# Causal attention: half of the transposed-score masks added by VectorE instead of TensorE

## The chip, the cores and the metric

The kernel runs on one core of a Trainium2 chip. One launch computes a whole stack of layers. The time is that of the device in microseconds (us), from one execution; a change is judged by the ratio of the medians of runs before and after. The engines of the core work in parallel, each through its own queue in order, and wait for one another by semaphores: TensorE (PE, matrix products into the banks), VectorE (DVE), ScalarE (ACT), GpSimd (POOL) and SyncE (SP, which starts DMAs).

## The reference

Four pairs of layers act on x of shape (16, 256, 128). The change touches only the last attention: 16 heads of 8 dimensions, a causal mask and a linear bias by distance.

```python
slopes = 2.0 ** (-8.0 / num_heads * (jnp.arange(num_heads) + 1.0))
bias = slopes[:, None, None] * dgrid[None, :, :]          # dgrid = key position - query position
alibi = jnp.where(dgrid[None, :, :] > 0, -jnp.inf, bias)  # later keys are masked
scores = jnp.einsum("bhqd,bhkd->bhqk", q, k) * scale + alibi
attn = jax.nn.softmax(scores, axis=-1)
ctx = jnp.einsum("bhqk,bhkd->bhqd", attn, v)
out = jnp.einsum("ble,fe->blf", ctx, w_out)
```

A last layer behind it (three products, a bias, tanh) is woven into the same loops, one unit of two sequences at a time.

## The kernel before

The last stage runs over 128 slots. Slot n is one pair of heads (8 pairs) of one sequence (16 sequences, S). For each slot TensorE computes the scores twice.

- `scores_a(n)`: scores with queries on the partitions, for the row maxima. Two products of the identity with the mask (L2288) open the sums in two banks, four score products (L2294) add to them. VectorE's `maximum(n)` (L2440) reduces them. GpSimd's `split` cuts the maxima of a sequence into three bf16 parts, TensorE's `maxima` turns them (L2348), ScalarE's `turn_maxima` copies them (L2565), and two DMAs on ScalarE's queue put them as further rows into the stacked queries.
- `scores_b(n)`: scores with keys on the partitions, the maxima already subtracted through those rows. Two mask products (L2306) open the sums, four score products (L2312) follow; the mask covers columns 0 to 255 of each of two banks. ScalarE's `exps(n)` (L2559) takes the exponential to SBUF, and TensorE's `values` (L2330) multiplies four slots of them by the values.

All engines run the same slot loop, `for s in range(-LEAD, SLOTS + END)`, written out by hand on each engine. In slot s TensorE computes B(s) and A(s + 14). Other steps hang on the slot number modulo 8 or 16, and the prediction uses that number:

- 1: `turn` ahead of B, `values` behind A (also 5, 9, 13). GpSimd's `split` stands in 1 and 9.
- 3 and 11: `maxima` ahead of B. In 3 the q/k projections `qk` (L2274) behind A.
- 4 and 12: `turn_context` (L2359) ahead of B, which needs `turn_maxima` of the same slot; that stands on ScalarE behind `exps` of slot 3 or 11. VectorE's `rest` in 4.
- 6 and 14: `turn_back`; 7 and 15: ScalarE's `context_back` (L2587) and TensorE's `project` (L2372).
- VectorE: `residual` in 0 and 8, `last_stats` in 9, `last_normal` in 11 (it waits for GpSimd's rsqrt, L2635, which stands behind `split`), `z_stats` in 12, `z_normal` in 14, `last_bias` in 15. All of them stand ahead of `maximum` of the slot.

Scores live in three homes of two banks each (0, 4, 6), given out in turn to B, A and a few other products (`turns`, `z_claim`, L2236). A product may begin in a home when the work that read what was there three turns ago is done: `z_max` for an A, `z_exp` for a B. So A(s + 15), in slot s + 1, takes the home of B(s) and waits for its exponential.

The mask for B is a bf16 constant of 256 columns, 0 or -1e30. `z_const` counts eight loads of constant rows into the stacked operands; TensorE waits for it once, at the head of the loop (L2397).

Of the kernel before, what the change touches and what calls it, by code (L numbers as in the profile page):

```python
# [23 lines left out]
ALU = mybir.AluOpType  # L24
# [3 lines left out]
P = 128  # L28
C = 128
SEQ = 256  # L30
# [43 lines left out]
def build(nc, x_in, packs, mapping_in, mapping_columns, z_rows, x_out, where):  # L74

    with ExitStack() as ctx:
# [6 lines left out]
        def sem(name):  # L83
            return ctx.enter_context(nc.semaphore(name))
# [53 lines left out]
        half = sb("half", [P, TU])  # L138
# [1956 lines left out]
        if "L3_both" in LAYERS:  # L2095
# [25 lines left out]
            z_ident = w("z_ident").bitcast(BF16)  # L2121
            z_mask = [w("z_mask_a").bitcast(BF16), w("z_mask_b").bitcast(BF16)]
            z_dram = [nc.dram_tensor(f"z_dram{x}", [UNITS, PARTS, UB, P, SEQ], BF16, kind="Internal").ap() for x in "qk"]
            z_ready, z_const = sem("z_ready"), sem("z_const")
            z_qk, z_vp, z_sa, z_sb = sem("z_qk"), sem("z_vp"), sem("z_sa"), sem("z_sb")
            z_hi, z_sub, z_mid, z_lo, z_vd = sem("z_hi"), sem("z_sub"), sem("z_mid"), sem("z_lo"), sem("z_vd")
            z_max, z_exp, z_mstep, z_mm, z_mc = sem("z_max"), sem("z_exp"), sem("z_mstep"), sem("z_mm"), sem("z_mc")
# [13 lines left out]
            for s in range(-LEAD, SLOTS + END):  # L2141
# [10 lines left out]
                if s >= 30 and s % 16 == 14:  # L2152
                    turns.append(("F", (s - 30) // 16))
            turn_of = {t: n for n, t in enumerate(turns)}

            def z_ln(u):
                return UNITS * z_l + (u if u < 4 else 2 * u - 3)
# [43 lines left out]
            def z_dma(sp):  # L2201
                l = z_l
                for p in range(2):
                    sp.wait_ge(x_done, freed(UNITS * l + p))
                    for half in range(2):
                        at = half * HALF + STACK
                        q, k = (m[p].rearrange("p b u t -> p (b u t)").bitcast(F32) for m in (z_qS, z_kS))
                        sp.dma_start(q[at:at + 3, :], z_rows[3 * half:3 * half + 3, :]).then_inc(z_const, 16)
                        sp.dma_start(k[at:at + 6, :], z_rows[6:12, :]).then_inc(z_const, 16)
                for u in range(UNITS):  # L2210
                    p = u % 2
                    sp.wait_ge(z_hi, u + 1)
# [43 lines left out]
            def z_pe(pe, l):  # L2256
# [24 lines left out]
                def scores_a(n):  # L2281
                    S, d, k = n // DUOS, n % DUOS, z_home("A", n)
                    p, b = S // 2 % 2, S % 2
                    if d == 0:
                        pe.wait_ge(z_got[S % 4], GET * (S // 4 + 1))
                    z_claim(pe, "A", n)
                    for r in range(2):
                        pe.matmul(BANK[:, k + r, P:P + SEQ], z_ident, z_mask[0], start=True, stop=False,  # L2288
                                  skip_group_check=True)
                    for t in (1, 0):  # L2290
                        for r in range(2):
                            rows = slice(r * HALF, r * HALF + ROWS_A)
                            at = 0 if t else SEQ
                            last = pe.matmul(BANK[:, k + r, at:at + (t + 1) * P], z_qS[p][rows, b, d, t * P:(t + 1) * P],  # L2294
                                             z_kS[p][rows, b, d, 0:(t + 1) * P], start=False, stop=True,
                                             skip_group_check=True)
                    last.then_inc(z_sa, 1)

                def scores_b(n):
                    S, d, k = n // DUOS, n % DUOS, z_home("B", n)  # L2300
                    p, b = S // 2 % 2, S % 2
                    if d == 0:
                        pe.wait_ge(z_mgot[S % 2], 32 * (S // 2 + 1))
                    z_claim(pe, "B", n)
                    for r in range(2):
                        pe.matmul(BANK[:, k + r, 0:SEQ], z_ident, z_mask[1], start=True, stop=False,  # L2306
                                  skip_group_check=True)
                    for t in (1, 0):
                        for r in range(2):
                            rows = slice(r * HALF, r * HALF + ROWS_B)  # L2310
                            at = 0 if t else P
                            last = pe.matmul(BANK[:, k + r, at:P if t else P + SEQ], z_kS[p][rows, b, d, t * P:(t + 1) * P],  # L2312
                                             z_qS[p][rows, b, d, t * P:SEQ], start=False, stop=True,
                                             skip_group_check=True)
                    last.then_inc(z_sb, 1)

# [77 lines left out]
                turn(1)  # L2394
                vals(0)
                qk(1)
                pe.wait_ge(z_const, 16 * 8)  # L2397
                for s in range(-LEAD, SLOTS + END):
                    if s >= 0 and s % 16 == 1 and s // 16 + 2 < UNITS:
                        turn(s // 16 + 2)  # L2400
# [23 lines left out]
            def z_dve(dve, l):  # L2424
# [9 lines left out]
                def maximum(n):  # L2434
                    S, d, k = n // DUOS, n % DUOS, z_home("A", n)
                    if d == 0 and S >= 2:
# [3 lines left out]
                    dve.tensor_reduce(z_mx[S % 2][:, d, :, :],  # L2440
                                      BANK[:, k:k + 2, 0:P + SEQ].rearrange("p r (m c) -> p r m c", m=3),
                                      AX.X, ALU.max).then_inc(z_max, 1)

                def join(S):
                    mx = z_mx[S % 2].rearrange("p u h m -> p h u m")
# [55 lines left out]
                for s in range(-LEAD, SLOTS + END):  # L2501
# [15 lines left out]
                        scale((s - 13) // 8)  # L2517
                    if s % 8 == 2 and 0 <= (s + 6) // 8 < BATCH:
                        join((s + 6) // 8)
                    if s + LEAD < ALL:  # L2520
                        maximum(s + LEAD)

            def z_act(act, l):
# [30 lines left out]
                def exps(n):  # L2554
                    k = z_home("B", n)
                    if n >= RING_E:
                        act.wait_ge(z_pv, (n - RING_E) // 4 + 1)
                    act.wait_ge(z_sb, n + 1)
                    act.activation(z_e[:, n % RING_E, :, :], BANK[:, k:k + 2, 0:P + SEQ], ACT.Exp).then_inc(z_exp, 1)  # L2559

                def turn_maxima(S):
# [345 lines left out]
```

## Time and profile before

| what | us |
|---|---|
| median of 3 runs (1097.32 to 1115.15) | 1109.66 |
| the profiled execution, whole | 1109.61 |
| its span, first to last instruction | 1107.8 |
| first and last start of the B mask products in it | 795.9 and 1083.6 |
| VectorE busy over the span | 635.0 |
| ScalarE busy over the span | 456.1 |
| mean granted clock of TensorE, of full speed | 0.852 |

In rows in order of time the first number is the start in us from the span's start, the second how long the instruction or merged run took, then engine, line, operation, what it writes and reads, its count, and in brackets how long the engine had been idle and what released it. "issue" is a wait that the profile ascribes to nothing.

### The profile page before, as it was taken

To read this page: it belongs to the slowest core of one execution; us is meant where nothing else is said; L and a number is where in the kernel's file an instruction comes from. 1 tells how busy PE (TensorE), PEld (TensorE's weight loads), DVE (VectorE), ACT (ScalarE), POOL (GpSimd) and SP (SyncE) were. 2 spreads that over 40 slices of the span, in tenths; PEclk is the share of its full clock that TensorE was granted. 3 is DMA by queue.
4 is the path that set the end of the run, shared out by engine and by line. 5 is a ranking of instruction groups with operands and counts; after the bars stand their busy time and mean duration, and the time that the engine had idled before them with its cause. 6 is when DMAs were issued, how large, how long until landed. Compare 5 with 4: busy or idle time off the path is not lost.

```text
span 1107.8 us, 18757 instructions
## 1 busy us (share of the span) xinstructions
PE 863.2 (78%) x6874; PEld 530.1 (48%) x6874; DVE 635.0 (57%) x1964; ACT 456.1 (41%) x788; POOL 345.6 (31%) x457
## 2 busy tenths in 40 slices
PE   4788888876778239999888879852688898989983
PEld 2344444455555126777777754421244444444442
DVE  3554565454375846466666568861655666565531
ACT  2565566832224106534111117621145545554451
POOL 2011112505344733435444336651111212121111
PEclk8888898989877659789888779986589989999986
DMA  9200000012311000000000000001222122212100
GB/s 356 71 1 1 1 1 11 28 51 82 99 52 34 22 3 1 1 1 1 1 1 1 1 1 1 1 11 58 90 78 71 55 65 79 66 58 66 73 11 20
DMA packets 41174, 44.92 MB, mean 41 GB/s; under 512 B 3412, under 2 KB 34260, under 8 KB 40660
## 3 DMA queue, kind: packets, MB, share of 16 engines
q1 hardware_dynamic: 38168, 39.09, 10.8%
q0 software_dynamic: 2048, 4.20, 1.3%
q8 instruction: 57, 0.93, 0.4%
q10 hardware_dynamic: 864, 0.39, 0.1%
q14 instruction: 37, 0.30, 0.1%
HBM read 26.76 MB, written 16.52 MB: 39 GB/s over the span
## 4 chain that ended last, share of the span: by engine, by line
PE 48%; DVE 21%; POOL 11%; issue 7%; ACT 6%; DMA 4%; SPq 2%; POOLq 0%; ACTq 0%; DVEq 0%
PE BANK L2330 3%; PE BANK L216 3%; PE BANK L308 3%; DVE shared L2440 2%; PE BANK L2306 2%; DVE xn L196 2%; PE BANK L2312 2%; PE BANK L2288 2%; PE BANK L1659 2%; SPq L2234 2%; DVE arena L382 2%; PE BANK L2294 2%; POOL f_in L923 2%; PE BANK L1042 2%; PE BANK L1052 2%
## 5 line engine op out<-in xcount | busy, mean ns | idle before, releaser
L2440 DVE TENSOR_REDUCE shared<-BANK 128x6 f32<-128x768 f32 x128 | 121.8, 953 | 106.8 <-PE BANK L2294 106.7
L360 ACT ACTIVATE shared<-BANK 128x1024 f32<-128x1024 f32 x128 | 125.3, 1025 | 89.1 <-PE BANK L291 88.7
L2559 ACT ACTIVATE z_mem<-BANK 128x768 f32<-128x768 f32 x128 | 103.3, 810 | 100.0 <-PE BANK L2312 99.2
L2288 PE MATMUL BANK<-W 128*128 128x256 bf16 x256 | 54.7, 299 | 30.2 <-issue 23.0
L308 PE MATMUL BANK<-shared,arena 128*32 128x256 f32 x1024 | 75.4, 416 | 0.2 <-ACT shared L360 0.2
L2306 PE MATMUL BANK<-W 128*128 128x256 bf16 x256 | 52.3, 288 | 8.8 <-DVE tmp L2430 6.8
L2656 POOL COPY shared<-shared 128x16 f32<-128x16 f32 x16 | 3.6, 228 | 175.9 <-DVE shared L2440 175.9
L291 PE MATMUL BANK<-arena 32*128 32x256 bf16 x512 | 49.6, 289 | 10.1 <-ACT shared L360 7.2
L2330 PE MATMUL BANK<-z_mem,W 128*32 128x256 f32 (+1 forms) x1024 | 51.1, 343 | 1.0 <-ACT z_mem L2559 1.0
L2294 PE MATMUL BANK<-arena 51*128 51x256 bf16 (+1 forms) x512 | 46.8, 265 | 0.0
L2054 ACT ACTIVATE arena<-BANK,arena 128x128 f32<-128x128 f32 x128 | 35.6, 370 | 26.0 <-PE BANK L1999 21.9
L891 ACT ACTIVATE arena<-BANK 128x256 f32<-128x256 f32 x46 | 17.7, 384 | 68.5 <-PE BANK L750 68.5
L196 DVE SCALAR_TENSOR_TENSOR xn<-X,mv,rstd 128x128 f32<-128x128 f32 x72 | 43.6, 664 | 3.1 <-POOL rstd L170 3.1
L2312 PE MATMUL BANK<-arena 54*128 54x128 bf16 (+1 forms) x512 | 44.9, 255 | 0.0
L1135 DVE SCALAR_TENSOR_TENSOR arena<-BANK,W,arena 128x510 f32<-128x510 f32 (+2 forms) x48 | 33.2, 739 | 17.3 <-ACT arena L1080 17.1
L308 PEld LDWEIGHTS BANK<-shared,arena 128*32 128x32 f32 x1024 | 28.3, 115 | 29.0 <-issue 16.9
L937 POOL DMA_INDIRECT z_mem<-f_out,f_pos x32 | 32.8, 1025 | 27.7 <-DMA f_out<-arena 19.1
L2288 PEld LDWEIGHTS BANK<-W 128*128 128x128 bf16 x256 | 14.9, 99 | 54.0 <-issue 41.3
L291 PEld LDWEIGHTS BANK<-arena 32*128 32x128 bf16 x512 | 16.1, 94 | 50.7 <-ACT shared L360 25.8
L923 POOL DMA_INDIRECT f_in<-z_mem,f_pos x32 | 31.4, 980 | 28.8 <-DVE z_mem L661 19.7
L2025 DVE SCALAR_TENSOR_TENSOR arena<-BANK,arena 128x128 f32<-128x128 f32 x96 | 33.4, 348 | 9.7 <-ACT arena L2054 7.4
L2330 PEld LDWEIGHTS BANK<-z_mem,W 128*32 128x32 f32 x1024 | 29.8, 114 | 19.0 <-issue 7.2
(322 smaller groups left out, 1986.9 us busy)
## 6 DMA issues: line engine op xcount, KB each, us to landing
z_dramq<-arena SPq DMA_DIRECT2D x16, 192.0 KB, 2.4
z_dramk<-arena SPq DMA_DIRECT2D x16, 192.0 KB, 2.6
arena<-z_dramq SPq DMA_DIRECT2D x32, 96.0 KB
arena<-z_dramk SPq DMA_DIRECT2D x32, 96.0 KB
f_in<-f_none SPq DMA_DIRECT2D x2, 1472.0 KB, 23.1
arena<-f_in SPq DMA_DIRECT2D x10, 256.0 KB, 3.6
f_out<-arena SPq DMA_DIRECT2D x10, 256.0 KB, 2.4
W<-w_dram SPq DMA_DIRECT2D x1, 2291.5 KB, 11.1
```

The costliest lines, as they stand in the source:

```text
L196: last = dve.scalar_tensor_tensor(xn[p][:, t, :], X[:, u * TU + t, :], mv[p][:, t, 0:1], rstd[p][:, t:t + 1].broadcast_to([P, C]), ALU.sub ...
L291: last = pe.matmul(BANK[:, 2 * (n % 2) + r, k * SEQ:(k + 1) * SEQ], a_ks[p][32 * g:32 * g + 32, j, b * SEQ + k * P:b * SEQ + (k + 1) * P], ...
L308: last = pe.matmul(BANK[32 * strip:32 * strip + 32, 4 + p, b * SEQ:(b + 1) * SEQ], a_v[p][:, at:at + WIN], a_w[(2 * m + q) % RING_W][:, r, ...
L360: act.activation(a_w[n % RING_W].rearrange("p r k s -> p (r k s)"), BANK[:, 2 * (n % 2):2 * (n % 2) + 2, :].rearrange("p b s -> p (b s)"), ...
L923: pool.indirect_dma_start(f_in[g], bass.IndirectOffsetOnAxis(ap=f_pos[:, n:n + 1], axis=0), f_xn[:, n, :], None).then_inc(f_sc[g], 16)
L2288: pe.matmul(BANK[:, k + r, P:P + SEQ], z_ident, z_mask[0], start=True, stop=False, skip_group_check=True)
L2294: last = pe.matmul(BANK[:, k + r, at:at + (t + 1) * P], z_qS[p][rows, b, d, t * P:(t + 1) * P], z_kS[p][rows, b, d, 0:(t + 1) * P], start= ...
L2306: pe.matmul(BANK[:, k + r, 0:SEQ], z_ident, z_mask[1], start=True, stop=False, skip_group_check=True)
L2312: last = pe.matmul(BANK[:, k + r, at:P if t else P + SEQ], z_kS[p][rows, b, d, t * P:(t + 1) * P], z_qS[p][rows, b, d, t * P:SEQ], start=F ...
L2330: last = pe.matmul(BANK[32 * j:32 * j + 32, SUMS, hb * SEQ + t * P:(hb + 1) * SEQ], z_v[p][:, at, 16 * r:16 * r + 32], z_e[:, n % RING_E, ...
L2440: dve.tensor_reduce(z_mx[S % 2][:, d, :, :], BANK[:, k:k + 2, 0:P + SEQ].rearrange("p r (m c) -> p r m c", m=3), AX.X, ALU.max).then_inc(z ...
L2559: act.activation(z_e[:, n % RING_E, :, :], BANK[:, k:k + 2, 0:P + SEQ], ACT.Exp).then_inc(z_exp, 1)
```

## The change

In slots whose number modulo 8 is 1, 3, 6 or 7 the two mask products of B are left out, and the first score products open the sums. VectorE gets a new step `cut` there, which waits for the score products, adds the mask to columns 0 to 255 of both banks in place and signals `z_cut`; ScalarE's exponential of these slots waits for `z_cut` instead of `z_sb`. `cut` stands on VectorE ahead of `maximum` and behind the other steps of its slot. The wait for the constant rows at the loop's head goes: their loads now count on the semaphores of the first q/k loads.

```diff
+            CUTS = (1, 3, 6, 7)
+            def z_cuts(n):
+                return len(CUTS) * (n // 8) + sum(k <= n % 8 for k in CUTS)
...
-                        sp.dma_start(q[at:at + 3, :], z_rows[3 * half:3 * half + 3, :]).then_inc(z_const, 16)
-                        sp.dma_start(k[at:at + 6, :], z_rows[6:12, :]).then_inc(z_const, 16)
+                        sp.dma_start(q[at:at + 3, :], z_rows[3 * half:3 * half + 3, :]).then_inc(z_got[2 * p], 16)
+                        sp.dma_start(k[at:at + 6, :], z_rows[6:12, :]).then_inc(z_got[2 * p], 16)
...
-                        pe.wait_ge(z_got[S % 4], GET * (S // 4 + 1))
+                        pe.wait_ge(z_got[S % 4], GET * (S // 4 + 1) + (16 * 4 if S % 2 == 0 else 0))
...
-                    for r in range(2):
-                        pe.matmul(BANK[:, k + r, 0:SEQ], z_ident, z_mask[1], start=True, stop=False,
-                                  skip_group_check=True)
+                    masked = n % 8 not in CUTS
+                    if masked:
+                        for r in range(2):
+                            pe.matmul(BANK[:, k + r, 0:SEQ], z_ident, z_mask[1], start=True, stop=False,
+                                      skip_group_check=True)
...
-                                             z_qS[p][rows, b, d, t * P:SEQ], start=False, stop=True,
+                                             z_qS[p][rows, b, d, t * P:SEQ], start=not masked, stop=True,
...
-                pe.wait_ge(z_const, 16 * 8)
...
+                def cut(n):
+                    k = z_home("B", n)
+                    dve.wait_ge(z_sb, n + 1)
+                    dve.tensor_tensor(BANK[:, k:k + 2, 0:SEQ], BANK[:, k:k + 2, 0:SEQ],
+                                      z_mask[1].unsqueeze(1).broadcast_to([P, 2, SEQ]), ALU.add).then_inc(z_cut, 1)
...
+                    if 0 <= s < SLOTS and s % 8 in CUTS:
+                        cut(s)
                     if s + LEAD < ALL:
                         maximum(s + LEAD)
...
-                    act.wait_ge(z_sb, n + 1)
+                    if n % 8 in CUTS:
+                        act.wait_ge(z_cut, z_cuts(n))
+                    else:
+                        act.wait_ge(z_sb, n + 1)
```

On VectorE, slots 8 to 11 of the first block that has `last_stats` and `last_normal`; the program of before (L2468 is the residual, L2440 a maximum, L2473 and L2477 the statistics, L2449 `join`, L2485 `last_normal`):

```order
L2468 TENSOR_TENSOR X<-X,BANK 128x256 [waits z_pr]
L2440 TENSOR_REDUCE shared<-BANK 128x6 [waits z_sa]
L2473 BN_STATS t_stats<-X 128x6 [waits z_res]
L2473 BN_STATS t_stats<-X 128x6 x3
L2477 BN_AGGR t_mv<-t_stats 128x2 [waits ln_stats]
L2477 BN_AGGR t_mv<-t_stats 128x2 x3
L2440 TENSOR_REDUCE shared<-BANK 128x6 [waits z_sa]
L2449 TENSOR_TENSOR shared<-shared 128x16 [waits z_mstep,z_max]
L2440 TENSOR_REDUCE shared<-BANK 128x6 [waits z_sa,z_join,z_mstep]
L2485 SCALAR_TENSOR_TENSOR shared<-X,t_mv,t_rstd 128x128 [waits ln_rstd]
L2485 SCALAR_TENSOR_TENSOR shared<-X,t_mv,t_rstd 128x128 x3
L2440 TENSOR_REDUCE shared<-BANK 128x6 [waits z_sa]
```

The same place of the changed program, from the statistics on (line numbers are higher by 6 to 12; L2453 is `cut`):

```order
L2485 BN_STATS t_stats<-X 128x6 [waits z_res]
L2485 BN_STATS t_stats<-X 128x6 x3
L2489 BN_AGGR t_mv<-t_stats 128x2 [waits ln_stats]
L2489 BN_AGGR t_mv<-t_stats 128x2 x3
L2453 TENSOR_TENSOR BANK<-BANK,W 128x2x256 [waits z_sb]
L2446 TENSOR_REDUCE shared<-BANK 128x6 [waits z_sa]
L2461 TENSOR_TENSOR shared<-shared 128x16 [waits z_mstep,z_max]
L2446 TENSOR_REDUCE shared<-BANK 128x6 [waits z_sa,z_join,z_mstep]
L2497 SCALAR_TENSOR_TENSOR shared<-X,t_mv,t_rstd 128x128 [waits ln_rstd]
L2497 SCALAR_TENSOR_TENSOR shared<-X,t_mv,t_rstd 128x128 x3
L2453 TENSOR_TENSOR BANK<-BANK,W 128x2x256 [waits z_sb]
L2446 TENSOR_REDUCE shared<-BANK 128x6 [waits z_sa]
```

One `cut` has come between the statistics and maximum(9), and one between `last_normal` and maximum(11).

On ScalarE, slots 10 to 13 of the program of before (L2581 copies the context, L2559 is an exponential, L2565 `turn_maxima`, L2574 the DMAs of the maxima, L2593 a copy for the last layer):

```order
L2581 ACTIVATE shared<-BANK 128x512 [waits z_t1,z_pv]
L2559 ACTIVATE z_mem<-BANK 128x768 [waits z_sb,z_pv] x2
L2565 ACTIVATE shared<-BANK 48x256 [waits z_mgot0,z_mm]
L2559 ACTIVATE z_mem<-BANK 128x768 [waits z_sb,z_pv]
L2574 DMA arena<-shared 3x8x256 [waits z_sb,z_mc]
L2574 DMA arena<-shared 3x8x256
L2593 ACTIVATE shared<-BANK 128x512 [waits t_out,ln_tp]
```

And of the changed program:

```order
L2598 ACTIVATE shared<-BANK 128x512 [waits z_t1,z_pv]
L2576 ACTIVATE z_mem<-BANK 128x768 [waits z_sb,z_pv]
L2576 ACTIVATE z_mem<-BANK 128x768 [waits z_cut,z_pv]
L2582 ACTIVATE shared<-BANK 48x256 [waits z_mgot0,z_mm]
L2576 ACTIVATE z_mem<-BANK 128x768 [waits z_sb,z_pv]
L2591 DMA arena<-shared 3x8x256 [waits z_sb,z_mc]
L2591 DMA arena<-shared 3x8x256
L2610 ACTIVATE shared<-BANK 128x512 [waits t_out,ln_tp]
```

Nothing has changed places on ScalarE; the exponential of slot 11, ahead of `turn_maxima`, waits for `z_cut` now.

## Rows read from the trace of the kernel before

**Rows 1.** Page, costliest groups: busy us, mean ns, idle before, releaser.
```profile
L2440 DVE TENSOR_REDUCE shared<-BANK 128x6 f32<-128x768 f32 x128 | 121.8, 953 | 106.8 <-PE BANK L2294 106.7
...
L2559 ACT ACTIVATE z_mem<-BANK 128x768 f32<-128x768 f32 x128 | 103.3, 810 | 100.0 <-PE BANK L2312 99.2
```

**Rows 2.** Instructions in order of time, slots 6 to 13 of one block.
```profile
963.83 0.38 ACT L2587 ACTIVATE shared<-BANK 128x256 f32<-128x256 f32 x1
964.26 0.71 PE L2372 MATMUL BANK<-W,shared 128*128 128x128 f32 x4 [0.64 <-ACT shared L2587]
964.81 0.38 PE L2306 MATMUL BANK<-W 128*128 128x256 bf16 x2
965.12 0.34 PE L2312 MATMUL BANK<-arena 54*128 54x128 bf16 x4
965.39 0.39 PE L2288 MATMUL BANK<-W 128*128 128x256 bf16 x2
965.56 0.81 ACT L2559 ACTIVATE z_mem<-BANK 128x768 f32<-128x768 f32 x1 [1.35 <-PE BANK L2312]
...
966.59 0.39 PE L2288 MATMUL BANK<-W 128*128 128x256 bf16 x2
...
967.18 0.39 PE L2306 MATMUL BANK<-W 128*128 128x256 bf16 x2
967.30 0.95 DVE L2440 TENSOR_REDUCE shared<-BANK 128x6 f32<-128x768 f32 x1
...
968.17 0.86 DVE L2473 BATCH_NORM_STATS2 t_stats<-X 128x6 f32<-128x128 f32 x4
...
969.36 0.92 DVE L2440 TENSOR_REDUCE shared<-BANK 128x6 f32<-128x768 f32 x1
...
971.83 0.29 PE L2348 MATMUL BANK<-W,shared 128*48 128x128 bf16 x2 [0.75 <-POOL shared L2664]
...
972.82 0.81 ACT L2559 ACTIVATE z_mem<-BANK 128x768 f32<-128x768 f32 x1 [1.43 <-PE BANK L2312]
...
973.06 1.14 DVE L2485 SCALAR_TENSOR_TENSOR shared<-X,t_mv,t_rstd 128x128 f32<-128x128 f32 x4 [0.89 <-POOL t_rstd L2635]
973.52 0.36 ACT L2565 ACTIVATE shared<-BANK 48x256 bf16<-48x256 f32 x1
973.99 0.63 PE L2359 MATMUL BANK<-W,shared 128*128 128x128 f32 x4 [0.68 <-issue]
...
977.16 0.39 PE L2288 MATMUL BANK<-W 128*128 128x256 bf16 x2 [0.38 <-DVE shared L2440]
```

**Rows 3.** Instructions in order of time: the q/k projections of three successive blocks.
```profile
878.53 1.12 PE L2274 MATMUL BANK<-xT,W 128*128 128x512 f32 x2
...
917.45 1.12 PE L2274 MATMUL BANK<-xT,W 128*128 128x512 f32 x2
...
953.97 1.12 PE L2274 MATMUL BANK<-xT,W 128*128 128x512 f32 x2
```

**Rows 4.** Groups by line and shape, span from 700 us: VectorE's additions from the banks.
```profile
L2468 DVE TENSOR_TENSOR X<-X,BANK 128x256 f32<-128x256 f32 x16 | 6.6, 413 | 9.3 <-PE BANK L2372 9.3
...
L2493 DVE TENSOR_TENSOR shared<-BANK,W 128x512 f32<-128x512 f32 x8 | 5.5, 692 | 8.9 <-PE BANK L216 8.2
```

**Rows 5.** Instructions in order of time: `rest` on VectorE and the copy behind it.
```profile
957.72 0.68 DVE L2430 TENSOR_TENSOR tmp<-BANK,arena 128x512 f32<-128x512 f32 x1
...
958.60 0.63 ACT L2543 ACTIVATE arena<-xn 128x512 bf16<-128x512 f32 x1 [0.81 <-DVE tmp L2430]
```

**Rows 6.** Stretches: length, busy us (count) of PE, PEld, DVE, ACT, POOL; PEclk, DMA.
```profile
897.00:905.00 8.00, 7.32 (x51) 3.47 (x54) 5.47 (x18) 3.29 (x5) 1.79 (x3) 0.59 0.17 61
933.00:941.00 8.00, 6.20 (x68) 2.90 (x62) 6.30 (x19) 3.93 (x7) 3.41 (x9) 1.00 0.21 68
...
1009.00:1015.00 6.00, 5.32 (x40) 2.48 (x40) 3.71 (x9) 2.65 (x5) 0.55 (x1) 0.72 0.20 73
1044.00:1049.00 5.00, 4.32 (x29) 2.39 (x30) 3.07 (x7) 1.91 (x4) 0.09 (x1) 0.66 0.01 2
```

More of the change, by code:

```diff
@@ L2123, in build @@
             z_dram = [nc.dram_tensor(f"z_dram{x}", [UNITS, PARTS, UB, P, SEQ], BF16, kind="Internal").ap() for x in "qk"]
-            z_ready, z_const = sem("z_ready"), sem("z_const")
+            z_ready, z_cut = sem("z_ready"), sem("z_cut")
             z_qk, z_vp, z_sa, z_sb = sem("z_qk"), sem("z_vp"), sem("z_sa"), sem("z_sb")
```

## Prediction

> **What bounds the kernel now.** I read the busy shares by stage first, then the waits behind the costliest groups, then the instructions of the last stage in order of time. The change touches only that stage (two score products per slot, 128 slots), the last layer's attention.
>
> The groups show that neither VectorE nor ScalarE is full there: the maxima on VectorE (128 x 0.953 us) waited 106.7 us for the A products, and the exponentials on ScalarE (128 x 0.810 us) 99.2 us for the B products [rows 1]. So the eye falls on TensorE. But the order of time shows that TensorE waits too, at fixed places in every 16 slots: 0.64 us ahead of the projection of slot 7, 0.75 ahead of the maxima's product of slot 11, 0.68 ahead of `turn_context` of slot 12, 0.38 for a maximum in slot 13 [rows 2]. A block of 16 slots takes 36.52 us (start to start of the q/k projections), 38.92 us where TensorE's clock falls [rows 3]. From slot 8 to slot 13 a chain through VectorE and GpSimd sets the pace: maximum(8) at 967.30, the statistics at 968.17, maximum(9) at 969.36, then GpSimd's `split` and rsqrt, then `last_normal` on VectorE at 973.06 [rows 2]. I number slots within 16; these rows are slots 6 to 13 of one block.
>
> **What the edits cost.** Removed: two mask products in each of 64 slots. In slot 7 the B products begin 0.31 us after the mask products (964.81 to 965.12) [rows 2], so TensorE is spared 64 x 0.31 = 19.8 us. What is left of B takes 0.27 us (965.12 to 965.39).
>
> Added: 64 adds on VectorE, 128x512, in the banks. The trace has none that writes a bank. The nearest row is `last_bias`, 128x512 from the banks with a second operand: 0.692 us; bounds are the 128x256 residual add, 0.413 us [rows 4], and the 128x768 maximum, 0.953 us [rows 1]. I take 0.69. Behind another instruction it costs VectorE about 0.61, since the next one starts some 0.08 us ahead of the recorded end (967.30 + 0.95 against 968.17) [rows 2]. A copy on ScalarE that waited for VectorE started 0.20 us after its releaser's end (957.72 + 0.68 to 958.60) [rows 5].
>
> The exponential of a changed slot therefore starts 0.27 + 0.11 + 0.69 + 0.20 = 1.27 us after B begins, if VectorE is free, against 0.75 before (964.81 to 965.56); the 0.11 is VectorE's start behind its products (A of slot 8 begins at 966.59, the next B at 967.18, the maximum at 967.30) [rows 2]. It is 0.52 later although B is shorter. The moved constant-row semaphore costs nothing: those loads stand in SP's queue ahead of the q/k loads that TensorE waits for anyway.
>
> Now the waits, block by block.
>
> Slots 3 to 8. The projection of slot 7 stands behind ScalarE's copy, and that behind exp(6): +0.52. TensorE comes about 0.18 earlier to slot 6, as q/k start earlier: net +0.34. In slot 7 nothing stands between B(7) and A of slot 8, which takes the home of B(7) and needs exp(7): 1.27 + 0.81 + 0.05 (ScalarE's end at 964.21 to TensorE at 964.26) = 2.13 after B(7) begins, against 1.78 before (964.81 to 966.59) [rows 2]: +0.35. Maximum(8) is 0.7 late.
>
> Slots 8 to 12. From maximum(8) to maximum(9) were 2.06 us; add(9) stands behind the statistics and makes it 2.67. From there to `last_normal` were 3.70 (`split` and rsqrt on GpSimd, unchanged). **Add(11) is queued behind `last_normal`**: 1.06 (1.14 less the overlap) + add 0.69 + 0.20 to ScalarE; exp(11) to `turn_maxima` 0.70 (972.82 to 973.52); from there to `turn_context` 0.47 (to 973.99) [rows 2]. Sum 2.67 + 3.70 + 1.06 + 0.69 + 0.20 + 0.70 + 0.47 = 9.49, against 6.69 before: +2.80. Before, maximum(11) stood behind `last_normal`, but exp(11) did not; that is what turns a wait of 0.68 into one of about 3 us.
>
> Slots 12 to 3. The 0.38 wait for a maximum in slot 13 is swallowed (-0.4, in the four blocks with `z_stats`). Slots 14 and 1 have other TensorE work (a product, the values) over the add; 15 loses like 7. I put the rest at nothing: four savings of 0.31 against a 0.5 late projection in slot 15 and 0.67 between 15 and 0.
>
> A block gains no time back: +0.70 + 2.80 - 0.40 = +3.1 us in four blocks, +3.5 in two without `z_stats`: 19.4 us. `last_normal` is not there in the first block, and the last slots have no A. There I count 0.52 at six places where TensorE waits for what stands behind an exponential (`turn_context` of the first block and of two blocks without q/k, one projection, two in the last slots): 3.1 us.
>
> The clock. In three of these six blocks the granted clock fell behind the waits of slots 11 and 12: means of 0.59, 0.72 and 0.66 of full speed, so part of it at the lower of two levels (1.2 of 2.4 GHz); the others stayed at 1.00, as from 933 to 941 [rows 6]. A block with a fall is 2.40 us longer [rows 3]. With a wait of about 3 us in slot 12 in place of 0.68, I expect a fall in each: 3 x 2.4 = 7.2 us.
>
> The Trainium skill (TensorE: Matmul & The Clock Gate, Part 1) says that the throttled clock is the default and that activity releases it. By that rule taking products away and lengthening waits both speak against this change; without it the forecast would stand at 1132 us, with it at 1139. The three falls of the trace agree.
>
> Sum: 19.4 + 3.1 + 7.2 = 29.7 us on the profiled execution's 1109.61 us (span 1107.8 and 1.8 around it), which is also the median (1109.66; runs from 1097.32 to 1115.15): **1139 us**. With the add at 0.41 or 0.95, three adds of a block on the chain move it by 6 x 3 x 0.27 = 5 us either way; falls in none or twice as many of the blocks by 7: own range 1127 to 1152.
>
> **Rivals.**
> The longer chain without new falls: the clock stays as it is, 1132 us. For it: waits of 0.75 and 0.68 left three blocks at 1.00. Against: the new one is four times as long.
>
> More falls: slots 7 to 10 also get waits (0.67 for A of slot 8, about 1 for A of slot 10), and the clock falls there as well, 6 x 2.4 more: 1154 us.
>
> Hidden: VectorE's 106.7 us of waiting [rows 1] take the 64 x 0.61 = 39 us of adds, and what TensorE is spared only fills its present waits: 1110 us. Against: the adds of slots 9 and 11 stand where VectorE runs back to back or waits for GpSimd.
>
> Faster: TensorE is the bound in most slots (7.32 us busy of 8 even at the low clock, 6.20 of 8 elsewhere [rows 6]) and the 19.8 us come off: 1090 us. In slots 1, 3 and 14 the add does lie under other products. Its deciding point is slot 7: without masks TensorE could begin A of slot 8 after 1.47 us, and the exponential ends after 1.44 plus the add, so the add would have to be nearly free; and add(11) would have to run ahead of `last_normal`, which the order forbids.
>
> The Trainium skill (Trainium Kernel Development and Optimization, Performance Expectations) warns that matmul busy time says little on nearness to the limit, since matmuls are pipelined; a reader who takes the busy share for the bound would arrive at 1090. The waits of the trace agree with the warning.
>
> **Chances.** Chain with falls 0.45 (1139), chain without new falls 0.18 (1132), more falls 0.10 (1154), hidden 0.14 (1110), faster 0.13 (1090). About 2%, here 22.2 us, is what a measurement of this kernel can tell from no change: the bounds are 1087.5 and 1131.9. Slower: nearly all of the first, half of the second, the third: 0.60. Faster: half of the last, 0.07. Same 0.33. The range of 8 in 10 leaves out the faster case and the far end of the slow ones: 1105 to 1156.
>
> **What would show it.** In the changed profile `turn_context` of slot 12 should wait about 3 us in each of six blocks, with add(11) directly behind `last_normal`; blocks should take 39 to 42 us; the granted clock should drop in each; the add should read near 0.69 us. I am wrong if add(11) is found ahead of `last_normal`'s end, if the blocks are shorter than 36.5 us, or if the wait of slot 12 stays under 1 us.

## The result and the profile after

The changed kernel took 1146.79 us (median of 4 runs, 1143.77 to 1151.07) against 1110.48 for the kernel before in the same job: a ratio of 1.0351 with an interval of 1.0304 to 1.0399, so it is slower. The forecast was 1139 us, 1105 to 1156. The profiled execution took 1151.07 us, 1149.1 of them span, at a mean granted clock of 0.828 (before: 1107.8 and 0.852). In the experiments a median is that of all runs, while a ratio leaves out runs more than 1.5% above the fastest of the same kernel; of `only11` that leaves one run of four, and its profile and that of `both` are of longer runs, so no size is taken from those two.

The page of the kernel after, the busy shares and the three groups that answer [rows 1]:

```profile
PE 874.3 (76%) x6746; PEld 529.0 (46%) x6746; DVE 674.3 (59%) x2028; ACT 455.0 (40%) x788; POOL 346.1 (30%) x457
...
L2446 DVE TENSOR_REDUCE shared<-BANK 128x6 f32<-128x768 f32 x128 | 121.7, 952 | 83.3 <-PE BANK L2299 81.7
L2576 ACT ACTIVATE z_mem<-BANK 128x768 f32<-128x768 f32 x128 | 102.9, 810 | 159.6 <-DVE BANK L2453 127.4
...
L2453 DVE TENSOR_TENSOR BANK<-BANK,W 128x512 f32<-128x512 f32 x64 | 44.4, 694 | 46.3 <-PE BANK L2319 45.9
```

The 64 adds are there (L2453) at 694 ns each, and 127.4 of the exponentials' 159.6 us of waiting are now put down to them. Before, 99.2 of 100.0 us were put down to TensorE [rows 1].

The same stretch of a block as [rows 2], slots 7 to 12, in order of time (start, length, engine, line, operation, and in brackets the idle time ahead and its releaser; L2366 is `turn_context`, L2379 the projection, L2293 the first products of A, L2497 `last_normal`, L2582 `turn_maxima`):

```profile
982.89 0.71 PE L2379 MATMUL BANK<-W,shared 128*128 128x128 f32 x4 [1.38 <-ACT shared L2604]
...
985.58 0.61 PE L2293 MATMUL BANK<-W 128*128 128x256 bf16 x2 [0.51 <-ACT z_mem L2576]
...
986.66 0.96 DVE L2446 TENSOR_REDUCE shared<-BANK 128x6 f32<-128x768 f32 x1 [0.86 <-PE BANK L2299]
...
988.73 0.67 DVE L2453 TENSOR_TENSOR BANK<-BANK,W 128x512 f32<-128x512 f32 x1
989.31 0.94 DVE L2446 TENSOR_REDUCE shared<-BANK 128x6 f32<-128x768 f32 x1
...
991.80 0.29 PE L2355 MATMUL BANK<-W,shared 128*48 128x128 bf16 x2 [0.70 <-POOL shared L2681]
...
993.03 1.14 DVE L2497 SCALAR_TENSOR_TENSOR shared<-X,t_mv,t_rstd 128x128 f32<-128x128 f32 x4 [0.84 <-POOL t_rstd L2652]
994.09 0.69 DVE L2453 TENSOR_TENSOR BANK<-BANK,W 128x512 f32<-128x512 f32 x1
...
994.87 0.81 ACT L2576 ACTIVATE z_mem<-BANK 128x768 f32<-128x768 f32 x1 [3.38 <-DVE BANK L2453]
...
995.58 0.36 ACT L2582 ACTIVATE shared<-BANK 48x256 bf16<-48x256 f32 x1
...
996.04 1.08 PE L2366 MATMUL BANK<-W,shared 128*128 128x128 f32 x4 [3.09 <-issue]
```

Add(11) starts at 994.09, directly behind `last_normal`, exp(11) behind it at 994.87, `turn_maxima` behind that. `turn_context` starts at 996.04, after 3.09 us of idle time; the waits below hold the sum of these. From maximum(8) at 986.66 to `turn_context` are 9.38 us, against 6.69 in [rows 2]. The clock shows here too: the two first products of A at 985.58, behind a wait of 0.51 us, took 0.61 us and the four of `turn_context` 1.08, where they take 0.39 and 0.63 at the full clock [rows 2]. In between, at 989.83, it had come back.

TensorE's waits in the last stage, from 795 to 1130 us (line, waited for: us in total, times, longest), kernel after:

```profile
PE BANK L2366 <- issue: 22.0, 8, 3.1
PE BANK L2379 <- ACT shared L2604: 14.2, 15, 2.0
PE BANK L2293 <- ACT z_mem L2576: 9.0, 16, 1.0
```

The same view of the kernel before, where A's products waited for no exponential:

```profile
PE BANK L2372 <- ACT shared L2587: 6.4, 10, 1.2
PE BANK L2359 <- issue: 6.0, 8, 1.3
```

The q/k projections of the kernel after, the first and three later blocks, as in [rows 3]:

```profile
805.25 2.08 PE L2279 MATMUL BANK<-xT,W 128*128 128x512 f32 x2
...
847.62 1.12 PE L2279 MATMUL BANK<-xT,W 128*128 128x512 f32 x2
...
889.20 1.12 PE L2279 MATMUL BANK<-xT,W 128*128 128x512 f32 x2
...
930.77 1.12 PE L2279 MATMUL BANK<-xT,W 128*128 128x512 f32 x2
...
972.08 1.12 PE L2279 MATMUL BANK<-xT,W 128*128 128x512 f32 x2
```

Blocks of 41.57 and 41.31 us stand where [rows 3] gave 38.92 and 36.52. To see the whole stage I cut it at q/k projections into the first block, the next four, and the rest to the span's end (columns as in [rows 6]). Kernel before:

```profile
807.35:842.02 34.67, 31.17 (x353) 15.07 (x351) 20.09 (x36) 17.53 (x27) 5.75 (x14) 0.97 0.22 72
842.02:990.50 148.48, 133.68 (x1493) 69.65 (x1489) 94.63 (x212) 77.10 (x121) 32.55 (x68) 0.98 0.21 66
990.50:1107.80 117.30, 91.57 (x978) 49.33 (x974) 50.93 (x117) 49.97 (x77) 16.54 (x34) 0.85 0.13 43
```

Kernel after:

```profile
805.25:847.62 42.37, 36.28 (x336) 16.38 (x335) 24.56 (x45) 17.81 (x27) 5.76 (x14) 0.76 0.19 64
847.62:1014.90 167.28, 136.11 (x1425) 69.00 (x1425) 114.26 (x245) 76.38 (x120) 32.63 (x68) 0.90 0.18 58
1014.90:1149.10 134.20, 95.99 (x930) 49.25 (x930) 65.02 (x140) 50.35 (x77) 16.59 (x34) 0.77 0.11 38
```

The stage grew by 7.70 + 18.80 + 16.90 = 43.4 us, somewhat more than the 36.3 between the medians. TensorE has 133 recorded products fewer and yet is 12.0 us longer busy (256.42 to 268.38), because the granted clock fell from 0.97, 0.98, 0.85 to 0.76, 0.90, 0.77; and it is idle 31.4 us longer (75.47 against 44.03). Both halves of the loss are in these two rows of numbers: waits, and a lower clock. Read in steps of 1 us from behind the first q/k projections to the last B products (at 1083.84 and 1123.67 us), the granted clock fell below 0.75 five times in the kernel before and 15 times in the changed one.

### The profile page after: what moved, and what is told of

It is laid out like the page before. It is cut to its first block, busy times and chain, and to the rows that moved or that the text cites. A ratio compares the mean times of both kernels' runs of the same rounds, so it can differ in the third digit from the quotient of the medians.

```text
span 1149.1 us, 18564 instructions
## 1 busy us (share of the span) xinstructions
PE 874.3 (76%) x6746; PEld 529.0 (46%) x6746; DVE 674.3 (59%) x2028; ACT 455.0 (40%) x788; POOL 346.1 (30%) x457
## 4 chain that ended last, share of the span: by engine, by line
PE 47%; DVE 20%; POOL 11%; issue 9%; ACT 7%; DMA 3%; SPq 2%; POOLq 0%; ACTq 0%; DVEq 0%
PE BANK L2337 4%; PE BANK L308 3%; PE BANK L216 3%; PE BANK L2319 2%; PE BANK L2293 2%; DVE xn L196 2%; DVE BANK L2453 2%; PE BANK L1659 2%; PE BANK L2299 2%; SPq L2239 2%; DVE arena L382 2%; POOL f_in L923 2%; PE BANK L1042 1%; PE BANK L291 1%; DVE shared L2446 1%
## 5 line engine op out<-in xcount | busy, mean ns | idle before, releaser
L2576 ACT ACTIVATE z_mem<-BANK 128x768 f32<-128x768 f32 x128 | 102.9, 810 | 159.6 <-DVE BANK L2453 127.4
L2293 PE MATMUL BANK<-W 128*128 128x256 bf16 x256 | 59.8, 322 | 37.6 <-DMA arena<-z_dramk 28.4
L2453 DVE TENSOR_TENSOR BANK<-BANK,W 128x512 f32<-128x512 f32 x64 | 44.4, 694 | 46.3 <-PE BANK L2319 45.9
L2337 PE MATMUL BANK<-z_mem,W 128*32 128x256 f32 (+1 forms) x1024 | 59.2, 382 | 2.4 <-ACT z_mem L2576 2.4
L2299 PE MATMUL BANK<-arena 51*128 51x256 bf16 (+1 forms) x512 | 50.7, 284 | 0.0
L2319 PE MATMUL BANK<-arena 54*128 54x128 bf16 (+1 forms) x512 | 48.2, 274 | 0.0
L2293 PEld LDWEIGHTS BANK<-W 128*128 128x128 bf16 x256 | 15.4, 102 | 65.3 <-DMA arena<-z_dramk 30.0
L2337 PEld LDWEIGHTS BANK<-z_mem,W 128*32 128x32 f32 x1024 | 32.9, 126 | 25.9 <-issue 13.5
L923 POOL DMA_INDIRECT f_in<-z_mem,f_pos x32 | 31.4, 980 | 28.9 <-DVE z_mem L661 19.8
```

The costliest lines, as they stand in the source:

```text
L923: pool.indirect_dma_start(f_in[g], bass.IndirectOffsetOnAxis(ap=f_pos[:, n:n + 1], axis=0), f_xn[:, n, :], None).then_inc(f_sc[g], 16)
L2337: last = pe.matmul(BANK[32 * j:32 * j + 32, SUMS, hb * SEQ + t * P:(hb + 1) * SEQ], z_v[p][:, at, 16 * r:16 * r + 32], z_e[:, n % RING_E, ...
L2453: dve.tensor_tensor(BANK[:, k:k + 2, 0:SEQ], BANK[:, k:k + 2, 0:SEQ], z_mask[1].unsqueeze(1).broadcast_to([P, 2, SEQ]), ALU.add).then_inc( ...
```

## The experiments

My theory: an add costs where TensorE comes to wait for something that stands behind it, above all at slot 11, and the waits cost a second time by the lower clock that follows them. Rivals: the adds cost wherever they stand (VectorE's time); the loss comes from the moved semaphore; what TensorE is spared never mattered.

All kernels start from the changed one unless it is said otherwise. "Slots 1, 3, ..." are counted within 16; the list `CUTS` and its modulus were edited. The table gives the ratio to the kernel before in the same job (its median there was 1110.31, 1113.08 or 1109.00 us), the stage as above (q/k projection of slot 3 to the span's end, one profile each), and one block with TensorE's waits above 0.1 us in it. Other blocks of the same profile differ: the four from the second q/k projection on took 38.51 to 40.35 us in no11 with waits of 4.28 to 6.14, 39.01 to 40.52 in changed_turn_first with 5.05 to 7.45, 39.64 to 40.21 in keep_busy with 4.52 to 6.70, and 39.26 to 44.74 in add_first with 5.32 to 5.99. The way to the stage, of which the edits touch only the first slots, took 794.59 us (const_rows_only) to 819.71 (both) in these profiles, so whole times carry a scatter that the stage column leaves out.

| kernel | median us | ratio (interval) | stage us | a block us | TensorE's waits in it us |
|---|---|---|---|---|---|
| before | 1110.48 | 1 | 300.45 | 36.52 | 3.80 |
| after | 1146.79 | 1.0351 (1.0304 to 1.0399) | 343.85 | 41.31 | 8.54 |
| no11 | 1131.2 | 1.0207 (1.0124 to 1.0290) | 324.23 | 40.18 | 6.14 |
| no7_11_15 | 1133.01 | 1.0209 (1.0155 to 1.0263) | 320.06 | 38.60 | 5.32 |
| add_first | 1153.42 | 1.0364 (1.0292 to 1.0435) | 338.77 | 41.20 | 5.99 |
| changed_turn_first | 1130.19 | 1.0167 (1.0117 to 1.0217) | 320.23 | 39.01 | 5.05 |
| keep_busy | 1139.77 | 1.0282 (1.0190 to 1.0373) | 324.32 | 40.21 | 4.52 |
| both | 1159.24 | 1.0388 (1.0305 to 1.0472) | | | |
| no_add | 1094.48 | 0.9835 (0.9784 to 0.9887) | 289.35 | 35.25 | 4.45 |
| const_rows_only | 1107.11 | 0.9962 (0.9923 to 1.0002) | 298.51 | | |
| cuts_1_5_13 | 1107.30 | 0.9909 (0.9852 to 0.9966) | 293.00 | 36.16 | 4.02 |
| turn_first | 1098.4 | 0.9834 (0.9757 to 0.9911) | 287.94 | 36.52 | 3.63 |
| turn_first_1_5_13 | 1098.22 | 0.9901 (0.9866 to 0.9936) | 286.20 | 36.17 | 3.87 |

**The add of slot 11 given back (no11).**

```
-            CUTS = (1, 3, 6, 7)                     # modulus 8
+            CUTS = (1, 3, 6, 7, 9, 14, 15)          # modulus 16
```

> The changed kernel, with the mask of slot 11 (of every 16) given back to TensorE; seven adds of every 16 slots' eight stay. Theory (the add queued behind last_normal makes exp(11), turn_maxima and turn_context late): the 3.08 us wait of turn_context in slot 12 falls to about 1 us, 2 to 3 us per block in six blocks and 0.9 in the first, and some of the clock's falls go: 1127 to 1134 us. Rival (the adds cost by VectorE's load, wherever they stand): one eighth of the 36 us comes back, 1142 us.

1131.2 us, in the expected band. In its profile `turn_context` of slot 12 is back at the old wait:

```profile
943.92 1.09 PE L2366 MATMUL BANK<-W,shared 128*128 128x128 f32 x4 [0.68 <-issue]
```

Giving back one add in eight brings 15.6 of the 36.3 us, and the two intervals do not touch. But the four products here took 1.09 us, where they take 0.63 at the full clock [rows 2]: this block's clock had fallen although its long wait was gone.

**That add alone, on the kernel before (only11).** `CUTS = (11,)`, modulus 16.

> The kernel before with one part of the change alone: only in slot 11 of every 16 is the mask of B added by VectorE; the other seven of eight adds are masks by TensorE again (the constant-row loads count as in the change). Theory: from last_normal to turn_context 1.06 + 0.69 + 0.20 + 0.70 + 0.47 = 3.12 us instead of 0.93, so turn_context is 2.2 us late and the block about 1.7 to 2.2; with one to three more falls of the clock 1122 to 1130 us. Rival (the cost is VectorE's load, one eighth of it): 1115 us.

One run took 1120.55 us, 1.45 below the theory's band, and three took 1137.45 to 1138.30, above it: no size can be read from that. What the kernel shows is the place: with no other add in it, `turn_context` waited 3.09 us.

**The add ahead of VectorE's other work in its slot (add_first).**

```
                 for s in range(-LEAD, SLOTS + END):
+                    if 0 <= s < SLOTS and s % 8 in CUTS:
+                        cut(s)
                     if s >= 16 and s % 8 == 0 and (s - 16) // 8 < BATCH:
                         residual((s - 16) // 8)
...
-                    if 0 <= s < SLOTS and s % 8 in CUTS:
-                        cut(s)
                     if s + LEAD < ALL:
                         maximum(s + LEAD)
```

> The changed kernel with the add standing first in its slot on VectorE, ahead of last_stats, last_normal, z_normal and last_bias; the work is the same. Theory: add(11) starts as soon as B(11) is there, turn_context about 1.5 us earlier per block, and the exponential of slot 9 some 1.2 us earlier: 1130 to 1138 us. Rival (VectorE's load): no change, 1147 us.

Missed: 1153.42 us, no better than the change, as the rival had it; so this time alone does not speak against VectorE's load. The wait of slot 12 did shrink from 3.08 to 1.88 us, but another arose in slot 0, where `last_bias` (L2505) now stands behind add(15), and B of slot 0 waits for it:

```profile
963.04 0.92 PE L2366 MATMUL BANK<-W,shared 128*128 128x128 f32 x4 [1.88 <-issue]
...
974.41 0.38 PE L2313 MATMUL BANK<-W 128*128 128x256 bf16 x2 [0.88 <-DVE shared L2505]
```

Its block has 2.5 us less of waits than the changed kernel's and is as long (41.20 against 41.31). The clock took the difference: in this block TensorE was busy 35.15 us at a mean granted clock of 0.88, in the changed kernel's 32.71 us at 0.92, with 356 recorded products in both. Why the clock fell more behind shorter waits stays open.

**The adds of slots 7 and 15 given back too (no7_11_15).** `CUTS = (1, 3, 6, 9, 14)`, modulus 16.

> The changed kernel with the adds of slots 7, 11 and 15 of every 16 given back to TensorE's products (left: 1, 3, 6, 9, 14). Beside no11 (1131) it asks what the adds of slots 7 and 15 cost. Theory: the projection and A of the next slot wait 0.34 + 0.35 us longer at each of these places; 13 of them give about 9 us: 1120 to 1124 us. Rival: these waits also let the clock fall, so that their removal brings more: 1108 to 1116. Second rival: they are hidden, and it stays at 1128 to 1134.

1133.01 us: the second rival. Its waits tell why:

```profile
937.09 0.71 PE L2379 MATMUL BANK<-W,shared 128*128 128x128 f32 x4 [1.38 <-ACT shared L2604]
...
943.92 0.38 PE L2293 MATMUL BANK<-W 128*128 128x256 bf16 x2 [0.77 <-ACT z_mem L2576]
```

The projection of slot 7 still waits 1.38 us instead of 0.64, since it is held by add(6) through exp(6) and the copy, and A of slot 10 waits 0.77 for exp(9), held by add(9). Giving back 7 and 15 takes off 0.34, 0.26 and 0.51 us ahead of A of slots 8, 10 and 0 (of the last, 0.28 comes back one step later, in a wait for VectorE's residual). The stage is 4.2 us shorter than in no11 in these two profiles, but the medians show nothing; the intervals would hide a few us.

**The adds where nothing waits behind them (cuts_1_5_13).** `CUTS = (1, 5, 13)`, modulus 16.

> The change with other slots: the add in slots 1, 5 and 13 of every 16, in each of which the values' products (1.44 us) stand between B and the product that takes its home, and no step on VectorE waits ahead of the add. Theory: the add is hidden and TensorE is spared up to 24 x 0.31 = 7.4 us: 1103 to 1107 us. Rival (an add costs wherever it stands, 36 us for 64, so 14 for 24): 1124 us.

1107.30 us against 1113.08 in its job, 0.3 above the expected band, at a ratio of 0.9909: the one set of adds that costs nothing. Its interval ends below 1 but overlaps that of `const_rows_only`, which has the same moved semaphore, so the ratio alone does not show a gain. The blocks do: at the full clock they take 36.00 to 36.16 us against 36.52, some 0.4 to 0.5 of the 3 x 0.31 us of products spared. The waits of the block are those of before with one exception (0.60 instead of 0.38 for a maximum), and its clock is close to that of before (0.98 and 0.85):

```profile
799.20:979.05 179.85, 160.77 (x1810) 82.53 (x1808) 123.25 (x263) 95.33 (x147) 38.30 (x82) 0.98 0.21 69
979.05:1092.20 113.15, 86.16 (x962) 47.22 (x958) 55.57 (x125) 50.12 (x77) 16.54 (x34) 0.87 0.13 45
```

It refutes the rival by which an add costs wherever it stands, 1124 us.

**No mask at all in the changed slots (no_add).**

```
-                    if n % 8 in CUTS:
-                        act.wait_ge(z_cut, z_cuts(n))
-                    else:
-                        act.wait_ge(z_sb, n + 1)
+                    act.wait_ge(z_sb, n + 1)
```

together with the call of `cut(s)` taken out.

> The changed kernel without the adds: in these slots no mask is applied at all, and the exponential waits for the products alone. It prices what TensorE is spared. Theory: 0.31 us in the six of eight slots outside 9 to 12, where the chain through VectorE and GpSimd sets the pace as before: 8 x 1.9 = 15 us under the kernel before, 1095 us. Rival (TensorE is the bound everywhere): 19.8 us, 1091 us. Rival (the spared work only fills waits): 1110 us.

1094.48 us, as expected, though the rival's 1091 is too near to be told apart: with adds that cost nothing the change would be worth 1.65%, some 18 us. So that is the ceiling of what TensorE was to be spared, and it also shows that the whole loss comes with the adds.

**Masks by TensorE and the add as well (both).** `masked = True` in the B products.

> The changed kernel with TensorE's mask products put back as well, so that the mask is added twice in these slots; only the adds are on top of the kernel before. Theory: the waits follow the exponentials, so a later B shifts them in six of eight slots: 10 to 15 us above the changed kernel, 1157 to 1162 us. Rival (VectorE alone sets the pace): as the changed kernel, 1147 us.

1159.24 us, as expected by its median. Its interval overlaps that of the change, so what the removed products give back inside the changed kernel is not measured by it.

**The other edit alone (const_rows_only).** `CUTS = ()`.

> The kernel before with the one other edit of the change alone: the semaphore of the constant rows moved to the first A products, no add anywhere. Theory: it costs and brings nothing, 1106 to 1115 us. Rival: TensorE, which no longer waits for these rows ahead of its slots, starts sooner, 1 to 3 us less; or the first block's loss in the changed kernel (7.7 us) comes from here, 1114 to 1118.

0.9962 with an interval that reaches 1: the moved semaphore costs nothing, as the prediction said (the 1 to 3 us less of the rival are not excluded), and the first block's loss is not from there: that block took 34.70 us, as before.

**Useless products in the long wait (keep_busy).**

```
+                    if s >= 0 and s % 16 == 12 and s < SLOTS:
+                        z_claim(pe, "B", s)
+                        for r in range(16):
+                            pe.matmul(BANK[:, z_home("B", s) + r % 2, 0:SEQ], z_ident, z_mask[1], start=True, stop=True,
+                                      skip_group_check=True)
                     if s >= 12 and s % 8 == 4 and (s - 12) // 8 < BATCH:
                         turn_context((s - 12) // 8)
```

> The changed kernel with sixteen more mask products (2.5 us) into the home that B(12) takes, ahead of turn_context of slot 12, where TensorE waits 3.08 us; B(12) overwrites them. Theory (the wait lets the clock fall, and that is some 2.4 us of each block's loss): the products lie in the wait, turn_context comes no later, and the blocks lose their falls: 1132 to 1138 us. Rival (the low clock behind the wait costs nothing, as VectorE sets the pace there): 1147 us; if the products are in the way, above it.

1139.77 us, 1.8 above the band, and its interval overlaps that of the change: by the times alone this is unclear. The two profiles say more: 128 more products, and the stage is 19.5 us shorter (324.32 against 343.85), with a clock of 0.88, 0.97 and 0.86 where the changed kernel had 0.76, 0.90 and 0.77:

```profile
809.98:848.90 38.92, 33.48 (x352) 16.52 (x350) 24.29 (x45) 17.70 (x27) 5.76 (x14) 0.88 0.21 69
848.90:1008.43 159.53, 135.63 (x1488) 71.44 (x1488) 114.03 (x245) 75.83 (x120) 32.55 (x68) 0.97 0.19 61
1008.43:1134.30 125.87, 91.28 (x978) 49.99 (x978) 64.86 (x140) 50.13 (x77) 16.57 (x34) 0.86 0.12 40
```

Every `turn_context` in it ran at the full clock (its longest product took 328 ns, against 448 in the changed kernel). So it was the idle time that cost the clock, and with the clock kept up the stage was shorter; how much of that a median keeps is not shown. The Trainium skill (TensorE: Matmul & The Clock Gate, Part 1) says that the throttled clock is the default state and activity releases it; this profile agrees, with 0.97 against 0.90 in the four blocks.

**The maxima turned ahead of the exponential, on the kernel before (turn_first).** ScalarE's order in slots 3 and 11:

```
-                    if s % 8 == 4 and 0 <= (s + 4) // 8 < BATCH:
-                        turn_maxima((s + 4) // 8)
...
+                    if s % 8 == 3 and 0 <= (s + 5) // 8 < BATCH:
+                        turn_maxima((s + 5) // 8)
                     if 0 <= s < SLOTS:
                         exps(s)
```

> The kernel before with one step moved: ScalarE's turn_maxima stands ahead of the exponential of slots 3 and 11, not behind it. Theory (turn_context of slot 12 waits 0.68 us for what stands behind exp(11)): the wait goes, where VectorE's maximum of slot 13 does not take its place, 0.7 us in some four blocks: 1105 to 1108 us. Rival (the wait has another cause): 1110 us.

1098.4 us, 0.9834: more than I expected, and faster than either kernel (the interval ends at 0.9911). `turn_maxima` (L2565) now runs ahead of exp(11), and `turn_context` has no wait at all, where it had 0.68 [rows 2]:

```profile
973.84 0.38 ACT L2565 ACTIVATE shared<-BANK 48x256 bf16<-48x256 f32 x1 [0.76 <-PE BANK L2348]
...
974.50 0.81 ACT L2559 ACTIVATE z_mem<-BANK 128x768 f32<-128x768 f32 x1 [0.28 <-PE BANK L2312]
...
974.93 0.66 PE L2359 MATMUL BANK<-W,shared 128*128 128x128 f32 x4
```

A block with the full clock is still 36.52 us. The gain lies where the kernel before lost its clock:

```profile
810.56:992.17 181.61, 163.74 (x1840) 84.67 (x1838) 114.51 (x248) 95.39 (x147) 38.29 (x82) 0.98 0.21 68
992.17:1098.50 106.33, 83.64 (x978) 46.02 (x974) 50.87 (x117) 49.77 (x76) 16.55 (x34) 0.92 0.14 48
```

The rest after the last q/k projection went from 117.30 to 106.33 us at 0.92 instead of 0.85: for the same 978 recorded products TensorE was busy 7.9 us less (91.57 to 83.64), so most of the gain there is the clock. In a block with the full clock the waits hardly changed in sum, 3.63 us against 3.80, as the wait for a maximum in slot 13 grew from 0.38 to 0.89.

**The same order in the changed kernel (changed_turn_first).** The edit just shown, made in the changed kernel.

> The changed kernel with one thing moved: ScalarE turns the maxima (0.36 us) ahead of the exponential of slots 3 and 11, not behind it, so turn_context of slots 4 and 12 no longer waits for the exponential that waits for the add. Theory: the wait of 3.08 us ahead of turn_context and the clock falls behind it are the larger part of the loss. The wait goes to 0.7 us or less; eight such places by 2.4 us are 19, and the five of eight turn_context that ran at the low clock run at the high one, another 5 to 12: 1115 to 1123 us. Rival: the late exponential of slot 11 holds up TensorE at its next place instead (the context products of slots 8 to 11), and only what giving back the one add gave comes back: 1128 to 1135.

1130.19 us: the rival. The wait of `turn_context` is gone, but half of it comes back in the same slot, where A, behind B(12), waits for the exponential behind the same late add:

```profile
915.02 0.38 ACT L2582 ACTIVATE shared<-BANK 48x256 bf16<-48x256 f32 x1
...
915.78 0.66 PE L2366 MATMUL BANK<-W,shared 128*128 128x128 f32 x4
...
916.82 0.69 DVE L2453 TENSOR_TENSOR BANK<-BANK,W 128x512 f32<-128x512 f32 x1
...
917.61 0.81 ACT L2576 ACTIVATE z_mem<-BANK 128x768 f32<-128x768 f32 x1 [2.21 <-DVE BANK L2453]
...
918.47 0.39 PE L2293 MATMUL BANK<-W 128*128 128x256 bf16 x2 [1.55 <-ACT z_mem L2576]
```

The clock did not come back either: 0.91 and 0.83 over the first five blocks and the rest, as in no11 (0.90 and 0.82). I expected it to return with the wait of `turn_context`; the waits left over were enough to keep it down.

**The two gains together (turn_first_1_5_13).** The order of `turn_first` and `CUTS = (1, 5, 13)`.

> Two versions put together: the maxima turned ahead of the exponential of slots 3 and 11, and the add by VectorE in slots 1, 5 and 13 of every 16 alone. Apart they gave 0.983 and 0.991 of the time before. Theory: one takes away a wait, the other TensorE's own work, so they add up: 0.975, or 1083 us, with 1080 to 1090 as the range. Rival: both save the same clock falls, and together they are no better than the first alone: 1093 to 1100.

1098.22 us, 0.9901: the rival. The two do not add up. `turn_first` alone (0.9834) is no worse and is the simpler version.

## Why the prediction was right, and where it missed

The direction, the range and the main cause held; the clock's term was far too small, and the forecast came near partly by luck.

- *The add takes 0.69 us and costs at slots 9 and 11.* Held: 694 ns; add(11) stood directly behind `last_normal`; 9.38 us from maximum(8) to `turn_context` against the 9.49 worked out and 6.69 before.
- *About 3 us ahead of `turn_context` of slot 12 in six blocks.* Held: 3.08 or 3.09 us in five, 2.93 in the sixth. `no11` shows that giving back this one add brings 15.6 us.
- *A later block is 3.1 us longer by the chain and 2.4 by the clock.* Held in the sum: the four blocks from the second q/k projection on are 18.80 us longer, against 4 x 3.1 + 3 x 2.4 = 19.6 (one of them had its fall before). In the block of 41.31 us the waits sum to 8.54 us, 4.74 more than before; eight slots without masks at 0.31 give back 2.5; of the 4.79 by which it is longer that leaves 2.5 for the clock, an estimate, and 2.3 for the chain instead of 3.1. Two of the four blocks had one fall of the clock and two had two, so a chain somewhat too long and falls not counted cancelled here. The blocks took 41.31 to 42.82 us, one of them above the 39 to 42 forecast.
- *The first block loses one 0.52 us.* Missed, by far: 7.70 us. This is the step that failed: **"With a wait of about 3 us in slot 12 in place of 0.68, I expect a fall in each: 3 x 2.4 = 7.2 us"**, counted over six blocks, with none in the first block and none in the last slots. In the first block `turn_context` waited 1.46 us and the projection 1.38, and the clock fell behind each (0.57 from 826 to 833 us, 0.50 from 836 to 845), so that the block's mean went to 0.76 from 0.97: TensorE was 5.11 us longer busy with 17 recorded products fewer, and only 2.59 us longer idle. Over the stage there were ten falls more instead of the three that the 7.2 us stand for. It is a mis-sized term, not a wrong mechanism.
- *The rest.* The terms left over for the stretch behind the last q/k projection are two blocks of 3.5 and five places of 0.52, 9.6 us. It grew by 16.90: 12.5 idle and 4.4 busy, at 0.77 instead of 0.85. Beside the 3.09 and 2.93 of slot 12, `turn_context` waited 1.65 and 2.01 us in the half blocks between and behind, where I had put 0.52 more than before (0.68 and 1.27). So the rival "more falls" holds in large part. Where it put them, behind the waits of slots 7 to 10, four of the six blocks had a second fall (0.52 from 859 to 866 us, 0.60 from 985.5 to 989.8, 0.50 from 1026.5 to 1033 and from 1071.2 to 1077.5), and the first block and the last slots had falls that it did not count. The time, 1146.79 us, lies between the forecast and that rival's 1154.
- *What TensorE is spared gains nothing.* Not measured inside the changed kernel, since `both` leaves it open; `no_add` and `cuts_1_5_13` show what it is worth where no chain takes its place, 1.65% for all 64 slots and 0.4 to 0.5 us a block for slots 1, 5 and 13. The prediction also put slots 12 to 3 at nothing; there the projection of slot 15 waits 0.29 and A of slot 0 0.51 us, given back by `no7_11_15` in part, without a measurable gain.
- *The constant rows' semaphore costs nothing.* Held.

How much of the loss is waits and how much is clock cannot be split exactly, since a slower TensorE also meets its releasers later. With 64 x 0.31 = 19.8 us of products gone, 31.4 us more idle and 43.4 us in all, about 32 us are left for the clock in the profiled execution, an estimate. By the same split the waits cost 11.6 us net of what was spared, against 22.5 forecast for the chain and the six places, and the clock 32 against 7.2: two errors that partly cancelled in the sum. `keep_busy` gives back 19.5 us of the stage in one profile, 14.9 of the whole execution (its run came to the stage 4.7 us later), and only 7 between medians; the changed kernel's profile took 1151.07 us, against a median of 1146.79. How large the clock's share is in the median stays open.

## What to carry to other kernels

Before work is moved to an engine with idle time, list what stands behind each new instruction in that engine's queue and which busy engine waits for that: the same add cost nothing in slots 1, 5 and 13, and in 6, 9 and 11 TensorE came to wait for it. Count every new wait of TensorE twice, as itself and as the clock that it may cost, in the first and last blocks as well. And where a short instruction releases TensorE, look whether it stands behind a long one that nobody needs yet: that reordering alone gave 1.7% here.

## What the runs showed of the hardware

The granted clock answered to waits that I had taken for harmless. In the kernel before, waits of 0.68 us left most blocks at 1.00, but taking them away in `turn_first` lifted the last stretch from 0.85 to 0.92; and `no11`, with waits of the same size there but 6.14 us in a block instead of 3.80, ran four of the eight `turn_context` behind a wait of 0.57 to 0.72 us at the low clock, where the kernel before ran two of nine (in a third the clock fell right behind it, at 1010.98 us).

In the changed kernel all six waits of about 3 us came with a fall, though not always at once: in two blocks the four products behind the wait still took 0.63 us, and the next ones fell to the low clock 1.5 us after their start, at 873.22 and 1040.53 us (0.66 and 0.69 over the next 5 us); in the others the four took about 1.09. Shorter waits did so only at times: behind the projection's 1.38 us of slot 7 the next mask products took 0.61 us at 859.34 and 1026.62, and 0.39 in the blocks of 900.00 and 941.57. For waits of this size the length alone does not tell which one brings the fall, and no experiment here shows what does.
